# First FFN of a two-layer model: expert lists of single row numbers, 32 runs of one batch and one expert, second product interleaved with the first

### What is the reference?

```python
capacity = max(1, int(Sz * CAP_FACTOR / E) + 1)          # 513
scores = softmax(einsum('bsd,ed->bse', x, router_w))
gate_vals, sel_idx = top_k(swapaxes(scores, 1, 2), capacity)
tokens = x[b_idx, sel_idx]
h = gelu(einsum('becd,edh->bech', tokens, w1) + b1)      # 256 -> 1024
y = einsum('bech,ehd->becd', h, w2) + b2                 # 1024 -> 256
out = zeros_like(x).at[b_idx, sel_idx].add(y * gate_vals)
```

### What was edited?

The lists hold one number for each row, the token's number plus one, and there is one list for each batch and expert; 16 turns of two tiles make them, with 0/1 matrices of 32 and 17 columns, the latter multiplied by the number on ScalarE. Each batch's lists go to DRAM and come back as rows, and are turned into columns of offsets. The gates travel as eight more columns of the gathered rows. A visit is one batch and one expert, two runs of 258 and 256 rows (pieces of 128, 128, 2 and 128, 128), so each expert's weights are loaded, rounded and split twice. In the second product the weights are stationary and the output has channels on its partitions; its bias is added on ScalarE and TensorE turns it back into rows. The second product of a middle part stands four parts behind the first, and the last three parts of a run stand in the next one. Three of the four loads of X for the next layer start when half of the rows have been added.

```diff
-    RB = 114
-    NB0 = B * CAP // RB
-    JB = 3
-    RN = JB * RB
-    assert NB0 * RB == B * CAP
+    RE = 2
+    PIECES = ((P, P, 2), (P, P))
+    ROWS = tuple(sum(n) for n in PIECES)
+    BASE = (0, ROWS[0])
+    PV = sum(len(n) for n in PIECES)
+    JB, RN = len(PIECES[0]), max(ROWS)
+    RUNS = B * E * RE
+    VISITS = B * E
+    AC, CC = 32, 17
+    LIST = AC * CC
...
-        norm_dram = nc.dram_tensor("norm_dram", [B * N, C], f32).ap()
+        norm_dram = nc.dram_tensor("norm_dram", [B * N, C + E], f32).ap()
+        list_dram = nc.dram_tensor("list_dram", [B * E * LIST], f32).ap()
...
+                sp.wait_ge(prob_made, GB * (b + 1))
+                sp.dma_start(norm_v[:, b * TB:(b + 1) * TB, C:C + E], prob[:, b * TB:(b + 1) * TB]).then_inc(x_stored, 16)
...
+            list_to = list_dram.rearrange("(b g k a c) -> b k a g c", b=B, g=2, k=4, a=AC)
+            list_from = list_dram.rearrange("(b e s) -> b e s", b=B, e=E)
+            LIST_MOVES = 16 * (4 + PV)
+
+            def turn_lists(b):
+
+                sp.wait_ge(packed_step, b + 1)
+                for k in range(4):
+                    sp.dma_start(list_to[b, k], packed[AC * k:AC * (k + 1), b, :, k]).then_inc(list_moved, 16)
+                sp.wait_ge(list_moved, LIST_MOVES * b + 64)
+                for r in range(RE):
+                    for j in range(2):
+                        c, at = 2 * r + j, BASE[r] + P * j
+                        sp.dma_start(ids[c * E:(c + 1) * E, b], list_from[b, :, at:at + P]).then_inc(list_moved, 16)
+                sp.dma_start(ids[4 * E:5 * E, b, 0:2], list_from[b, :, 2 * P:2 * P + 2]).then_inc(list_moved, 16)
+                sp.wait_ge(list_moved, LIST_MOVES * (b + 1))
+
+            load_w1(0)
+            load_w2(0)
...
+            def next_weights(x, e):
+                sp.wait_ge(w_lo_made, 4 * x - 2)
+                load_w1(e)
+                sp.wait_ge(w_lo_made, 4 * x)
+                load_w2(e)
+
...
+            def x_again(n):
+                g0, g1 = PARTS[n]
+                sp.dma_start(X[:, g0 * GT:g1 * GT], acc_v[:, g0 * GT:g1 * GT]).then_inc(x_back[n], 16)
+
+            for u in range(2):
+                sp.wait_ge(scattered[u], F0_ROWS[u] // 2)
+            for n in range(3):
+                x_again(n)
+            sp.wait_ge(w_lo_made, 4 * VISITS)
...
+            def number_rows(n):
+
+                act.wait_ge(c_hot, n + 1)
+                if n >= 2:
+                    act.wait_ge(packed_ready, n - 1)
+                for a in range(TP):
+                    nc.scalar.activation(hot_ci[:, n % 2, a], hot_c[:, n % 2, a], ACT.Identity, scale=id_col[:, TP * n + a:TP * n + a + 1]).then_inc(ci_hot, 1)
+
+            act.wait_ge(r_const, 3)
+            for n in range(T // TP):
+                number_rows(n)
...
+            def finish_y(q, v, u, turned_y):
+
+                for c in range(K):
+                    act.wait_ge(f_ready, K * q + c + 1)
+                    if not (isinstance(q, int) and q < 2):
+                        act.wait_ge(yt_ready, turned_y)
+                    nc.scalar.activation(yT[:, u, c, 0:ROWS[u]], bank[6 + c][:, 0:ROWS[u]], ACT.Identity, bias=b_now[:, v, M + c:M + c + 1]).then_inc(yT_made, 1)
...
+            def visits(i):
                 for v in range(2):
-                    act.wait_ge(b1_made, 2 * i + v + 1)
-                    for r in range(JB):
-                        q = 2 * JB * i + JB * v + r
+                    x = 2 * i + v
+                    more = not (isinstance(x, int) and x == VISITS - 1)
+                    act.wait_ge(b1_made, x + 1)
+                    for r in range(RE):
+                        q, s, n = 4 * i + RE * v + r, RE * v + r, ROWS[r]
                         for m in range(M):
                             act.wait_ge(hid_ready, M * q + m + 1)
-                            nc.scalar.activation(hid_hi[:, m], bank[2 + m % 4][:, 0:RN], ACT.Gelu,
-                                                 bias=b1_now[:, v, m:m + 1]).then_inc(hid_hi_made, 1)
-                            if not (first_pair(i) and v == 0 and r == 0 and m < 4):
+                            nc.scalar.activation(hid_hi[:, m, 0:n], bank[2 + m % 3][:, 0:n], ACT.Gelu,
+                                                 bias=b_now[:, v, m:m + 1]).then_inc(hid_hi_made, 1)
+                            if not (first_pair(i) and s == 0 and m < 4):
                                 act.wait_ge(hid_lo_made, M * q + m - 3)
-                            nc.scalar.activation(hid[:, m % 4], bank[2 + m % 4][:, 0:RN], ACT.Gelu,
-                                                 bias=b1_now[:, v, m:m + 1]).then_inc(hid_made, 1)
-                        if r == 1 and not (last_pair and v):
-                            round_weights(2 * i + v + 1, 1 - v)
-
-            expert_runs(0, False)
-            with act.Fori(1, E // 2 - 1) as i:
-                expert_runs(i, False)
-            expert_runs(E // 2 - 1, True)
+                            nc.scalar.activation(hid[:, m % 4, 0:n], bank[2 + m % 3][:, 0:n], ACT.Gelu,
+                                                 bias=b_now[:, v, m:m + 1]).then_inc(hid_made, 1)
+                            if m in (0, 5) and more:
+                                round_weights(x + 1, 1 - v, 2 * r + m // 5)
+                            if m == 2 and not (first_pair(i) and s == 0):
+                                finish_y(q - 1, v if r else 1 - v, 1 - r, pieces_upto(i, s - 2))
+
+            visits(0)
+            with act.Fori(1, VISITS // 2 - 1) as i:
+                visits(i)
+            visits(VISITS // 2 - 1)
+            finish_y(RUNS - 1, 1, 1, pieces_upto(0, RUNS - 2))
...
-            nc.vector.tensor_copy(pay[:, :, :, 2], prob[:]).then_inc(pay_step, 1)
-            dve.wait_ge(pay_step, 1)
-            nc.vector.tensor_tensor(gate_rest[:], prob[:], pay[:, :, :, 2], ALU.subtract).then_inc(pay_step, 1)
-            dve.wait_ge(pay_step, 2)
-            nc.vector.tensor_copy(pay[:, :, :, 3], gate_rest[:]).then_inc(pay_step, 1)
-            dve.wait_ge(pay_step, 3)
-            nc.vector.tensor_tensor(pay[:, :, :, 4], gate_rest[:], pay[:, :, :, 3], ALU.subtract).then_inc(pay_step, 1)
...
+            def over_experts(hot_of, iota, n, of, step):
+                return nc.vector.tensor_tensor(hot_of[:, step % 2].rearrange("p t e h -> p (t e) h"),
+                                               iota[:].rearrange("p (o h) -> p o h", o=1).to_broadcast([P, TP * E, n]),
+                                               of[:, TP * step:TP * (step + 1)].rearrange("p t (e o) -> p (t e) o", o=1).to_broadcast([P, TP * E, n]), ALU.is_equal)
+
+            def list_step(step):
+
+                if step >= 2:
+                    dve.wait_ge(packed_ready, step - 1)
+                    dve.wait_ge(ci_hot, TP * (step - 1))
+                over_experts(hot_c, iota_c, CC, lo_tok, step).then_inc(c_hot, 1)
+                over_experts(hot_a, iota_a, AC, hi_tok, step).then_inc(a_hot, 1)
+
+            def list_packed(b):
+                dve.wait_ge(packed_ready, TB // TP * (b + 1))
+                nc.vector.tensor_copy(packed[:, b].rearrange("p g k c -> p (g k c)"), bank[4 + 3 * b][:, 0:8 * CC]).then_inc(packed_step, 1)
+
+            def list_ids(b, from_bank):
+
+                dve.wait_ge(id_ready, b + 1)
+                flat = [t[:, b] for t in (pick_tok, put_tok)]
+                nc.vector.tensor_scalar(flat[0], from_bank, 1.0, float(N * b - 1), ALU.max, ALU.add).then_inc(ids_made, 1)
+                nc.vector.tensor_scalar(pad[:, b], from_bank, 0.0, float(2 * B * N), ALU.is_equal, ALU.mult).then_inc(ids_made, 1)
+                dve.wait_ge(ids_made, 3 * b + 2)
+                nc.vector.scalar_tensor_tensor(flat[1], from_bank, float(N * b - 1), pad[:, b], ALU.add, ALU.add).then_inc(ids_made, 1)
+
+            for step in range(T // TP):
+                list_step(step)
+                if step == TB // TP + 1:
+                    list_packed(0)
+            list_ids(0, bank[0][:, 0:PV * E])
+            list_packed(1)
+            dve.wait_ge(f_bias, 16)
...
+            def modulate_picked(q, g, e, b, put, half):
+
+                u = g % RE
+                n = ROWS[u]
+                if half == 0:
+                    dve.wait_ge(turned, q + 1)
+                    if put is not None:
+                        dve.wait_ge(f_made, put)
+                    nc.vector.tensor_scalar(gate_f[:, g, 0:len(PIECES[u])], picked[:, u, 0:len(PIECES[u]), bass.ds(C + e, 1)].rearrange("p j o -> p (j o)"),
+                                            1.0, None, ALU.mult).then_inc(gate_copied, 1)
+                    for k in range(K):
+                        nc.vector.tensor_scalar(pT[:, k, 0:n], bank[k][:, 0:n], mod_col[:, 0, 3, k, b:b + 1],
                                                 mod_col[:, 0, 2, k, b:b + 1], ALU.mult, ALU.add).then_inc(pT_made, 1)
-                dve.wait_ge(pT_made, pT_count(n[2], r) - 2)
```

(224 more changed lines are left out.)

340 lines of the change are left out of this document (109 added, 231 removed).

### What did one profiled run look like?

How to read it: one execution, slowest core, us unless ns; L and a number is a source line. 1 busy time by engine, 2 the same in 40 slices (tenths; PEclk the granted TensorE clock), 3 DMA queues, 4 the chain that set the end, 5 groups by cost and what they waited for, 6 DMA issues and landing times.

```text
span 1491.3 us, 23453 instructions
## 1 busy us (share of the span) xinstructions
PE 1300.1 (87%) x7694; PEld 1086.4 (73%) x7695; DVE 901.7 (60%) x2516; ACT 543.7 (36%) x1054; POOL 448.2 (30%) x341
## 2 busy tenths in 40 slices
PE   7988898643569999999999899999995299999996
PEld 4566456522469999999999566666664189999996
DVE  4477456789957576657665427777768633333332
ACT  3322232210026554665455232222220155555552
POOL 1001000104855566656553201111101123333332
PEclk9999799865579999999999899999998599999998
DMA  6002000310033444344433710000000622212220
GB/s 236 1 1 93 21 1 29 126 45 0 0 97 57 85 101 98 50 92 99 100 50 74 268 79 29 29 29 28 28 29 27 253 71 33 33 32 35 36 34 10
DMA packets 81087, 94.63 MB, mean 63 GB/s; under 512 B 24608, under 2 KB 72240, under 8 KB 78720
## 3 DMA queue, kind: packets, MB, share of 16 engines
q1 hardware_dynamic: 43584, 67.50, 12.8%
q0 software_dynamic: 37440, 26.32, 11.2%
HBM read 64.24 MB, written 30.31 MB: 63 GB/s over the span
## 4 chain that ended last, share of the span: by engine, by line
PE 65%; issue 21%; DVE 10%; ACT 1%; DMA 1%; POOL 1%; DVEq 0%; POOLq 0%; ACTq 0%; SPq 0%
PE bank L1682 12%; PE bank L1865 9%; PE bank L1888 9%; PE bank L1697 9%; PE bank L1731 6%; PE bank L1702 4%; DVE hot_lo L1105 2%; PE bank L1820 2%; PE bank L1824 2%; PE bank L1740 2%; PE bank L1747 2%; PE bank L1735 2%; DVE count_out L1018 1%; PE bank L1664 1%; PE bank L1826 1%
## 5 line engine op out<-in xcount | busy, mean ns | idle before, releaser
L492 POOL TENSOR_TENSOR rstd<-var_eps,half 128x4 f32<-128x4 f32 x48 | 57.7, 1203 | 555.6 <-DVE var_eps L874 555.6
L719 ACT ACTIVATE hid_hi<-bank,b_now 128x342 fp32r<-128x342 f32 x192 | 105.4, 549 | 181.0 <-PE bank L1682 181.0
L571 POOL DMA_INDIRECT acc_dram<-y_out,slot_tok x72 | 148.2, 2058 | 72.0 <-DVE y_out L1205 50.1
L1182 DVE TENSOR_TENSOR hid_lo<-hid,hid_hi 128x342 fp32r<-128x342 f32 x192 | 97.9, 516 | 82.4 <-ACT hid L723 81.6
L1865 PE MATMUL bank<-oT,w_now 128*128 128x128 f32 x1248 | 147.3, 277 | 0.0
L1865 PEld LDWEIGHTS bank<-oT,w_now 128*128 128x128 f32 x1248 | 144.1, 194 | 0.1
L1888 PE MATMUL bank<-e_w,o_midT 128*128 x624 | 141.0, 379 | 0.0
L1697 PE MATMUL bank<-w_hi,hid_hi 128*114 128x256 f32 x576 | 140.4, 283 | 0.0
L1697 PE MATMUL bank<-w_lo,hid_hi 128*114 128x256 f32 x576 | 138.7, 280 | 0.0
L797 ACT ACTIVATE o_midT<-bank,o_b 128x128 f32<-128x128 f32 x312 | 85.0, 382 | 132.9 <-DVE o_b L1440 123.3
L1682 PE MATMUL bank<-pT_hi,w_hi 128*128 128x342 f32 x384 | 124.3, 324 | 2.9 <-DVE pT_lo L1140 2.9
(11 more groups left out here) (303 smaller groups left out, 2591.9 us busy)
## 6 DMA issues: line engine op xcount, KB each, us to landing
w_raw<-L_ffn_w_in SPq DMA_DIRECT2D x16, 1024.0 KB, 7.6
e_w<-ew_in SPq DMA_DIRECT2D x16, 1024.0 KB, 15.3
feat_dram<-feat_n SPq DMA_DIRECT2D x8, 514.0 KB, 3.5
norm_dram<-xn SPq DMA_DIRECT2D x8, 512.0 KB, 3.0
acc_dram<-X SPq DMA_DIRECT2D x8, 512.0 KB, 3.8
y_dram<-X SPq DMA_DIRECT2D x8, 512.0 KB, 2.9
X<-L_attn_x_in SPq DMA_DIRECT2D x1, 2048.0 KB, 17.6
X<-acc_dram SPq DMA_DIRECT2D x1, 2048.0 KB, 8.7
```

The lines of the kernel that those rows point to most:

```text
L571: nc.gpsimd.indirect_dma_start(out=acc_dram, out_offset=bass.IndirectOffsetOnAxis(ap=slot_tok[0:RB, blk // NB0, blk % NB0:blk % NB0 + 1], ...
L719: nc.scalar.activation(hid_hi[:, m], bank[2 + m % 4][:, 0:RN], ACT.Gelu, bias=b1_now[:, v, m:m + 1]).then_inc(hid_hi_made, 1)
L1182: nc.vector.tensor_tensor(hid_lo[:, m], hid[:, m % 4], hid_hi[:, m].bitcast(f32), ALU.subtract).then_inc(hid_lo_made, 1)
```

### How long did it take before?

| of the profiled execution | |
|---|---|
| its own time / its span | 1493.06 us / 1491.3 us |
| TensorE busy | 1300.1 us, 87% |
| VectorE, ScalarE, GpSimd busy | 901.7, 543.7, 448.2 us |
| 370 to 410 us: TensorE, VectorE, GpSimd busy | 21.11, 40.00, 33.89 us, granted clock 0.50 |
| 520 to 700 us: TensorE, VectorE, ScalarE busy | 180.00, 120.68, 92.09 us, granted clock 1.00 |
| 835 to 840 us: TensorE busy | 4.14 us, granted clock 0.50 |
| one GELU on 128 x 342 (two for each middle part) | 549 and 541 ns |
| one low half of the middle, 128 x 342, VectorE | 516 ns |
| rounding 128 x 1024 weights, ScalarE / low half, VectorE | 1060 / 1220 ns |

### Did it help?

Change in run time: -2.7%.

The changed kernel takes 1453.16 us (median of four runs, 1452.21 to 1454.14) against 1493.12 us (1491.52 to 1494.82) of the kernel before beside it: a ratio of 0.9732, interval 0.9715 to 0.9749, 40 us less. The profiled execution has a span of 1452.2 us against 1491.3.

The account below looks back on a forecast made before the run. The prediction took VectorE to bound the list building and TensorE at full clock the runs. Its terms summed as 1491.7 - 39 - 2 - 2 + 1 = 1450 us, range 1433 to 1470.

Parts of the forecast that it names:

- the main stage: Building of the expert lists in the first FFN change: 16 shorter turns instead of 32, about 39 us off the path.
- The step on the runs: Expert runs of the first FFN change: 400 us before, about 397 without stalls after, so they stay at about 400 us.
- the small term for X: Next layer's start: most of X can be loaded half-way through the runs, worth perhaps 2 us.
- the account of what bounded the old lists: Old list building, 58 us: bound by VectorE, 32 turns of a 1095 ns comparison with a small one beside GpSimd.
- the start of the threshold search: Before the search: the four copies that split the gate go, some 2 us less.
- The new turn: List building: a turn takes an estimated 1.0 us, 1.15 with ScalarE and TensorE behind it; 16 turns, 18 to 19 us.
- The matmuls: Runs after the change: 3,072 matmuls of about 257 columns, 366 us.
- The transposes: Runs after the change: 320 transposes, 27 us, at 0.085 us each.
- The 4 us that the forecast set aside for stalls: Runs: an allowance of 4 us for stalls on top of about 397 us.
- some 4 us of fill: Runs: a few us of fill, counted within the about 397 us without stalls.
- The danger that the forecast named: Runs: ScalarE's extra roundings and y copies starve TensorE by 3 us in each of 32, 1545 us; chance of slower 0.06.
- about 80%: Runs: rounding the weights twice loads ScalarE and VectorE to about 80%, which the lag of four parts should cover.

### Why the total came out as forecast, and where a step of it missed

The forecast was 1450 us; measured are 1453.2. The direction and the main stage were right. The step on the runs and the small term for X were wrong, and so in part was the account of what bounded the old lists. Errors of opposite sign nearly cancelled: the gain was put 6 us too low for the lists, 1.5 for the start of the threshold search and 2 for the rest of the program, and too high by 9 us for the runs and 3 for X. That the total came within 3 us is in part luck.

**The main cause is the shorter list stage.** From the tokens' slots to the first gather the profile shows 61.0 us before and 18.1 after, and from there to the first product 11.8 and 9.4: together 45 us off the path, where 39 were forecast. As forecast, 32 turns, of 1.76 us each, become 16, with 18.0 us of VectorE's comparisons instead of 60.6. The forecast called the old turns bound by VectorE, and that is only a part of it. In each turn after the first, VectorE's small comparison took 0.82 us and ended 0.09 us after GpSimd's product of the turn before; in the first turn, with no product beside it, it took 0.23, and VectorE came to the next turn's comparison after 1.17 us (354.88 to 356.05). So about 0.59 us of each of the 31 later turns, an estimated 18 of the 45 us, were time in which VectorE counted as busy and stood behind GpSimd. The rest is fewer and shorter comparisons. The change took away both at once, and no run separates them. The new turn was sized too long, 1.15 us with ScalarE and TensorE behind VectorE; it took 0.95, since both fit under the two comparisons of 0.69 and 0.44 us, which overlap a little. With the new lists put into the old kernel and its 24 runs left as they were, the time was 1452.5 us, as good as that of the whole change.

**The start of the search** gained 3.5 us where 2 were forecast. The four copies stood there for 2.2 us, as forecast; the rest is one cast, which took 1.56 us while GpSimd filled the payload and takes 0.33 now. The 72-element comparison shows the same: 0.82 us beside GpSimd's product, 0.23 at its shortest. That VectorE and GpSimd share a pair of ports, and that one waits while the other holds it, is what the Trainium skill states in "SBUF — State Buffer", Who interferes with whom; both pairs of numbers agree with it.

**The step that failed: "the runs stay at about 400 us".** They went from 400.9 to 410.1 us. The matmuls were sized right: 192 in a visit (one batch and one expert) at 0.119 us make 22.8 us of its 25.5. The transposes were not. Twenty of them at 0.085 us were to take 1.7 us; they stand in five groups of 0.98, 0.36, 0.36, 0.36 and 0.13 us, together 2.2, and about 0.4 us more goes because the first matmul behind each group leaves 0.2 us until the next instead of 0.12. In all a visit takes 1.0 us more than the 24.5 of the forecast, 16 us in 16 visits. The 0.5 us too many within the groups are nearly all two transposes of a piece of two rows, the 513th token and a filler: with that piece turned as a full block the kernel took 1445.6 us, 7.6 less, and 7 less than with the new lists in the old kernel. The turning back of y, which the output with channels on its partitions needs, was priced about right: with these 160 transposes made twice the time rose by 15.4 us, 0.096 us for each. It takes back most of the 22 us that fewer columns save (24 x (48 x 0.158 + 72 x 0.119) = 388 us of matmuls before, 3,072 x 0.119 = 366 after). The 4 us that the forecast set aside for stalls were not needed, as TensorE's waits show none from 420 to 780 us, and of some 4 us of fill about 1.6 came (410.1 less 16 x 25.53). So 9 of the 16 us are left.

**The interleaving brought no gain; the plain order, with the waits left in their places, brings a loss.** The old runs kept TensorE busy without interleaving. With all eight parts of the first product ahead of the second again, in the new runs of 256 rows with three banks for the first product and ScalarE's added copies and roundings, the kernel took 1476.3 us, 23 more. Most of that is one wait of TensorE in each run, for ScalarE's copies of y, and whether a later place for it would spare the loss was not tried. The danger that the forecast named, ScalarE starving TensorE by 3 us in each run, came in kind in that order, with 0.7 us; with the second product four parts behind the first no such wait shows. ScalarE was busy for 71% of the stretch from 520 to 700 us and VectorE for 68%, where about 80% had been forecast.

**The early load of X** was to bring 2 us; the step from the last matmul to the next layer's first product became 1.1 us longer instead. There was nothing to gain there, as the kernel before did not wait for X either: it asked for the first two parts at 818.90 and 819.35 us, these landed 4.4 us later (median), and VectorE took up their rows at 828.28, without an idle gap before. TensorE waited 5.4 us for the normed rows, before 4.1. In the changed kernel the norm's variances are ready at 792.6 us, but its root stands on GpSimd behind the rows still to be added and some fills, and begins at 794.14. That its place there costs these 1.6 us was read from the trace and not tried. The 2.2 us that the rest of the program gained lie mostly in the next 24 matmuls, 11.63 us instead of 12.98. They begin at 798.95 us, with a granted clock of 0.50 until 800 and 0.89 from there to 805; before they began at 835.86, with 0.50 until 840 and 0.92 to 845, so more of them ran at the lower level of 1.2 GHz. TensorE had been idle from 790.25 to 795.69 us, and before from 828.28 to 832.33. Why the rise came sooner was not tried.

### What carries over to other kernels?

A short stage can hold more than a long one in which the busiest engine is full: 61 us of list making gave 45 us with what follows it, and the 400 us of runs gave nothing. An engine that counts as busy can be waiting: compare an instruction's usual length with its shortest, here 0.82 us with 0.23. Where an engine is full, price every instruction put on it by rows of its own shape, and count the one that follows it. Measure the parts of a change alone before they are kept: here the lists alone were as fast as everything together.

### What had not been expected of the hardware

Two transposes of two rows took 0.62 us (0.98 less the 0.36 of four full ones), 0.31 each, where a full 128 x 128 one took 0.09. Weight loads of the changed kernel, in TensorE's timeline, stand like this around them:

```profile
602.00 0.25 PEld L1738 LDWEIGHTS bank<-ident,picked 128*128 128x128 f32 x2
602.41 0.35 PEld L1738 LDWEIGHTS bank<-ident,picked 2*128 2x128 f32 x3 [0.17 <-issue]
602.93 0.13 PEld L1738 LDWEIGHTS bank<-ident,picked 2*128 2x128 f32 x1 [0.17 <-issue]
```

The line with x3 holds one load of two rows and the two full ones behind it. A load of two rows is as long as one of 128 (0.13 us against 0.14), but it starts 0.17 us after the end of the load before it, where a full one starts 0.11 us after the start of the one before. The Trainium skill states in "TensorE: Matmul & The Clock Gate", LDWEIGHTS, that a load's time depends on its columns and not on its rows. For the length of the load the trace agrees. In the stream the transposes of two rows cost more all the same: with full blocks in place of these 32 the kernel was 7.6 us faster. Why the load of two rows starts late was not tried.
